# One attention block of TensorE work: the unit moves behind the products with the values

## What was changed

In every block the call of `unit` stands behind the call of `values`. Nothing else is edited; the waits inside both functions go with them.

```diff
                     scores_of(block, 1)
-                    unit(n, e)
                     if block >= 4:
                         values((block - 4) // 2, block % 2 == 1)
+                    unit(n, e)
                     if block >= 2:
                         transposes(block - 2, 1)
```

## What the kernel has to compute

```python
q = (x @ Wq)...; k, v = (x @ Wkv)...           # 16 heads of 64, x is the layer-normed input
s = einsum('bhid,bhjd->bhij', q * Dh**-0.5, k)
gm = max(s, axis=-1)
p = where(causal_mask, 0.0, exp(s - gm))
num = einsum('bhij,bhjd->bhid', p, v)
out = num / (sum(p, axis=-1) + EPS)
x = x + out @ Wo + bo
x = x + ffn(layernorm(x))                      # sigmoid router, 8 experts, a shared expert
```

## Baseline

| what | value |
|---|---|
| time, median of 3 runs | 1334.57 us (1333.95 to 1334.83) |
| the profiled execution's own time | 1334.56 us |
| its span | 1332.4 us |
| TensorE matmul busy | 1274.7 us (96%) |
| VectorE busy | 976.3 us (73%) |
| ScalarE busy | 899.1 us (67%) |
| GpSimd busy | 662.6 us (50%) |
| TensorE's share of the chain that ended last | 88% |
| matmul busy from 400 to 700 us | 298.22 of 300 us, granted clock 1.00 |

### Its profile

The page is one execution under the profiler, slowest core; times in us unless marked ns, Lnnn a source line. Parts: engine busy times, 40 slices in busy tenths (PEclk is TensorE's granted clock), DMA queues, the critical chain, the costliest instruction groups (busy, mean ns, idle before and its releaser), DMA issues.

```text
span 1332.4 us, 36688 instructions
## 1 busy us (share of the span) xinstructions
PE 1274.7 (96%) x14536; PEld 885.8 (66%) x14536; DVE 976.3 (73%) x2077; ACT 899.1 (67%) x1961; POOL 662.6 (50%) x814
## 2 busy tenths in 40 slices
PE   4899999999999999999999999999999999869898
PEld 2566666666666666666666666666666666658787
DVE  5877777777777777777777777777777778768886
ACT  2677777777777777777777777777777777624343
POOL 1665555555555555555555555555555555313222
PEclk8999999999999999999999999999999999969999
DMA  6222121121112222222222121121112222000000
GB/s 186 49 49 49 42 49 45 46 49 43 33 40 49 50 49 49 49 49 49 49 49 49 42 49 45 45 49 43 33 40 50 49 49 65 2 1 9 16 16 25
DMA packets 34341, 59.89 MB, mean 45 GB/s; under 512 B 7104, under 2 KB 17408, under 8 KB 34176
## 3 DMA queue, kind: packets, MB, share of 16 engines
q1 hardware_dynamic: 29952, 55.50, 17.3%
q10 hardware_dynamic: 4224, 2.10, 0.5%
HBM read 5.15 MB, written 2.10 MB: 5 GB/s over the span
## 4 chain that ended last, share of the span: by engine, by line
PE 88%; DVE 6%; issue 2%; ACT 2%; POOL 1%; DMA 1%; SPq 0%; DVEq 0%; ACTq 0%; POOLq 0%
PE s_ps L894 29%; PE o_ps L929 18%; PE turned L905 15%; PE m_ps L862 10%; PE m_ps L853 9%; PE turned L1074 2%; DVE neg_max L641 1%; PE turned L1064 1%; DVE xT L681 1%; DVE stats L600 1%; PE turned L1076 1%; POOL probs L389 1%; ACT probs L441 1%; PE s_ps L1034 1%; PE s_ps L1035 1%
## 5 line engine op out<-in xcount | busy, mean ns | idle before, releaser
L641 DVE TENSOR_REDUCE neg_max<-s_ps 128x1 f32<-128x1024 f32 x512 | 621.4, 1214 | 296.6 <-PE s_ps L894 296.5
L360 POOL TENSOR_SCALAR probs<-probs,rden 128x1024 f32<-128x1024 f32 (+7 forms) x512 | 376.4, 748 | 513.1 <-DVE rden L658 513.1
L450 ACT COPY probsT<-turned 128x1024 f32<-128x1024 f32 (+7 forms) x512 | 330.1, 645 | 263.8 <-PE turned L905 260.6
L441 ACT ACTIVATE probs<-s_ps,neg_max 128x1024 f32<-128x1024 f32 (+7 forms) x512 | 382.6, 747 | 48.7 <-DVE s_ps L647 41.9
L905 PEld LDWEIGHTS turned<-ident,probs 64*128 64x128 f32 x4608 | 192.6, 138 | 154.8 <-issue 108.3
L929 PE MATMUL o_ps<-probsT,v 128*64 128x128 f32 (+1 forms) x3456 | 295.0, 309 | 0.0
L929 PEld LDWEIGHTS o_ps<-probsT,v 128*64 128x64 f32 x3456 | 212.8, 137 | 95.1 <-issue 63.6
L905 PE MATMUL turned<-ident,probs 64*128 64x64 f32 x4608 | 249.6, 231 | 7.7 <-ACT probsT L450 2.8
L894 PE MATMUL s_ps<-k_high,q_high 64*128 64x512 f32 x512 | 246.6, 482 | 10.7 <-DMA k_low_swap<-k_low 7.9
L894 PE MATMUL s_ps<-k_high_swap,q_high_swap 64*128 64x512 f32 x512 | 246.9, 482 | 3.1 <-ACT probs L441 3.1
L894 PE MATMUL s_ps<-k_low,q_high 64*128 64x512 f32 x512 | 202.5, 395 | 0.0
(11 more groups left out here) (130 smaller groups left out, 1524.4 us busy)
## 6 DMA issues: line engine op xcount, KB each, us to landing
q_high_swap<-q_high SPq DMA_DIRECT2D x64, 256.0 KB, 3.4
q_low_swap<-q_low SPq DMA_DIRECT2D x64, 256.0 KB, 4.3
k_high_swap<-k_high SPq DMA_DIRECT2D x64, 128.0 KB, 2.2
k_low_swap<-k_low SPq DMA_DIRECT2D x64, 128.0 KB, 2.3
stream<-in_L_attn_x SPq DMA_DIRECT2D x4, 512.0 KB, 5.8
out<-wqk ACTq DMA_DIRECT2D x8, 256.0 KB, 2.3
wo<-in_L_attn_Wo SPq DMA_DIRECT2D x1, 512.0 KB, 6.7
wqk<-in_L_attn_Wq SPq DMA_DIRECT2D x1, 448.0 KB, 6.5
```

Of the source, the lines that this page charges most:

```text
L360: nc.gpsimd.tensor_scalar(pr[:, 0:(t + 1) * P], pr[:, 0:(t + 1) * P], rden[:, s % STEPS:s % STEPS + 1], 1.0, ALU.mult, ALU.mult).then_inc( ...
L441: nc.scalar.activation(probs[s % P_SLOTS][:, 0:(t + 1) * P], s_ps[k][:, 0:(t + 1) * P], ACT.Exp, bias=neg_max[:, s % STEPS:s % STEPS + 1], ...
L450: nc.scalar.copy(probsT[group % 3][:, row:row + t + 1, block % 2, :].rearrange("p j (r q) -> p r j q", r=2), turned[:, :, 0:(t + 1) * DH]. ...
L641: nc.vector.tensor_reduce(neg_max[:, s % STEPS:s % STEPS + 1], s_ps[k][:], AX.X, ALU.max, negate=True)\
```

## Measured

Change in run time: +0.35%.

| what | before | after |
|---|---|---|
| time, median of 7 runs each | 1333.95 us (1332.93 to 1334.85) | 1338.11 us (1337.08 to 1341.34) |
| ratio to before, 95% interval | | 1.0035 (1.0023 to 1.0046) |
| span of the profiled execution (its own time) | 1332.4 us (1334.56) | 1337.2 us (1339.38) |
| TensorE matmul busy | 1274.7 us | 1277.5 us |
| one pair of heads, mean of 30 pairs | 35.259 us | 35.396 us |

The account below looks back on a forecast made before the run. The prediction took TensorE to bound the kernel through the attention and summed 1334.57 + 1.2 (borders) + 1.8 (wait) = 1337.6 us. It predicted 1337.5 us, range 1334.3 to 1341.5, with chance 0.49 of over 0.2% slower.

Parts of the forecast that it names:

- both terms: On TensorE: border costs of 1.2 us, and block 4's products waiting for the copy of the heads, 1.8 us.
- TensorE sets the pace, and a stall on it is not given back: Through the attention: TensorE matmuls busy 298.22 of 300 us, so no slack gives back a wait.
- Nothing is to be counted in block 0: In block 0 the copy of the heads comes earlier, so no wait was counted.
- The products wait about 0.06 us in block 4, in some 30 pairs 1.8 us: Block 4: without the fill, products stand at 615.22 us and wait for the copy and its signal.
- The borders cost 0.01 us in each of 124 fill blocks, 1.2 us: Blocks with a wide fill: 1.94 us at worst against 1.88 us, estimated at 0.01 us more each.
- the forecast's own way to no slowdown: Second scores' 0.11 us border covers the copy's signal, hidden weight load evens borders: 1334.6 us; within 0.2% had chance 0.43.
- The sum, 3.0 us: Whole kernel: borders 1.2 us plus wait 1.8 us, added to 1334.57 us.

## Afterwards

### Why the time came out as forecast, though both terms were mis-sized

The main cause of the 4.16 us is a wait for the copy of the heads, in block 4 of 30 pairs, 0.16 us each. In that block, as in block 0, the products with the values may start only when ScalarE has emptied their accumulation bank. Before the change a fill of 0.91 us stood between the second scores and the products and hid that copy; with the fill gone from there TensorE stands, as the copy ends late: on ScalarE the 0.60 us copy of the last fill goes ahead of it. Four runs show it: with block 4 alone put back in the old order the kernel took 1333.25 us (ratio to before 0.9995); with block 4 alone in the new order 1339.25 us (1.0033); with all blocks in the new order but the copy moved one place up on ScalarE 1333.84 us (0.9998); with the copy moved one place down 1360.0 us (1.0191). Besides, the new order cost 0.6 us once, in the last pair; why was not followed.

- "TensorE sets the pace, and a stall on it is not given back." Right. Block 4 grew by 0.157 us, and the other seven gave back none of it: they take 30.682 us with the stall and 30.684 us where block 4 alone is back in the old order and nothing stalls. The 4.7 us of 30 such blocks lie within the 3.1 to 6.1 us that the runs give for the loss.
- "Nothing is to be counted in block 0." Right in 29 of 30 pairs. There the copy follows the exponentials directly, with no copy of a fill ahead of it, and the second scores still cover it: from the second scores to the products it is 0.90 us after the change. In the second pair of all, a copy of the input stands ahead of it on ScalarE, and there the products of block 0 wait as in block 4, 1.05 us behind the scores and 0.14 us behind the copy's end.
- "The products wait about 0.06 us in block 4, in some 30 pairs 1.8 us." The mechanism was right and its size was not. The forecast set the copy's end, 615.24 us, against a start at 615.22 us and allowed about 0.04 us for the signal. The trace shows 0.14 us from the copy's recorded end to the first product, in all 30 pairs, and so 0.16 us of wait and 4.7 us in all. The recorded end of an instruction is not the moment at which the engine that waits for it starts. The Trainium skill, "Perfetto Trace Analysis", section "DVE / Act Engine Instruction", says that the reported end is where the semaphore update is pushed, and that its propagation comes after and isn't in the profile; the 0.14 us here agree with its direction, and it gives no size.
- "The borders cost 0.01 us in each of 124 fill blocks, 1.2 us." This term was zero. In block 1 the fill took 0.91 us and the products behind it 0.97 us; after the change the products take 0.92 us and the fill behind them 0.96 us, so 1.88 us both times, and in each of the eight blocks the two pieces together take the same before and after within 0.002 us, by the mean of 30 pairs. The 1.01 us from which the term came was a fill ahead of transposes of the input in the first pair, which use all 128 rows; ahead of a block's own transposes it is 0.96 us. The fill's first weight load is hidden behind the products as the products' load had been hidden behind the fill. The two rows of weight loads below, both of block 4, the first of the kernel before and the second of the changed one, start inside the other piece's matmuls: 0.42 us ahead of the products' start at 616.13 us, and 0.11 us ahead of the fill's start at 618.88 us. So this half of the forecast's own way to no slowdown came true; the other half, that the gap behind the second scores already covers the copy's signal, failed by the 0.16 us of wait in block 4.
- The sum, 3.0 us, was near the 4.2 us measured because one term was too large by 1.2 us and the other too small by 2.9 us. The direction and the cause were right; that the size came out so near was in part luck, as the two errors had opposite signs.

Weight loads of TensorE before:

```profile
615.71 0.14 PEld L929 LDWEIGHTS o_ps<-probsT,v 128*64 128x64 f32 x2 [0.29 <-issue]
```

and after:

```profile
618.77 0.28 PEld L853 LDWEIGHTS m_ps<-xT,wqk 128*64 128x64 f32 x4
```

The Trainium skill, "TensorE: Matmul & The Clock Gate", section "Architectural detail: the array is 16× 32×32, not 1× 128×128", says that TensorE's queue can pull weight loads ahead of matmuls in flight; both rows agree. So the order of these two pieces makes no difference where nothing is waited for.

### What to carry to other kernels

Two independent pieces of an in-order queue changed places here, and the work between them cancelled; what was left was a wait inside one of them, now met earlier by the length of the other. For every wait inside such pieces, set the new start against the releaser's end plus the signal's own delay, read from a place in the same trace where a wait of this kind binds, and not against the recorded end alone. The trace of the kernel before had such a place: the second scores of block 4, which start 0.14 us after the ACTIVATE of the exponentials ends (its rows stand in the next section). With 0.14 us in place of 0.04 the forecast would have had the 0.16 us that were measured. Where a wait appears, the order on the releasing engine can be the cure: here moving one copy one place up took the whole 0.35% back with the new order kept.

### What the runs showed of the hardware

From the recorded end of a ScalarE copy out of PSUM to the start of the matmul that waits for it were 0.14 to 0.15 us, in 30 pairs of the changed kernel and again with the copy moved 0.58 us later. The products' first weight load started 0.11 us after that end (617.63 to 617.74 us), so it waited too.

The second scores of a block wait for exponentials. These leave two rows, an ACTIVATE and a read of its accumulator. In block 4 of the changed kernel the scores started 0.14 us after the first ended (615.88 + 0.69 = 616.57 to 616.71 us) and 0.05 us after the second (616.66 us). The kernel before has the same 0.14 us there (613.49 + 0.70 = 614.19 to 614.33 us):

```profile
613.49 0.70 ACT L441 ACTIVATE probs<-s_ps,neg_max 128x512 f32<-128x512 f32 x1
614.33 0.49 PE L894 MATMUL s_ps<-k_high,q_high 64*128 64x512 f32 x1
```

In blocks 0, 3, 4, 5 and 7 of its 30 pairs that distance is 0.13 to 0.16 us. Counted from the ACTIVATE, the delay is that of the copy; which of the two rows sends the signal is not shown.

A stall of 0.16 us right behind scores stood in the list of waits under "issue", without a releaser; one of 0.75 us (1.65 - 0.90 us; the view has it as 0.69) was named after the copy. The small one was found by the distance between starts in a block against the same distance in its neighbours.
